# A three-layer decoder on eight cores: one load queue in order of use, table loads at chosen places, low halves on other engines, and a new order of the work

## The chip, the cores and the metric

The kernel runs on the 8 NeuronCores of one Trainium2 chip as one launch. The metric is device time in microseconds (us) of the slowest core. Each core works on 2 of 16 sequences, and no core waits for another; all read the same weights from memory.

## The reference, cut to what matters

For every sequence of 112 rows with 256 features (and a context of 375 rows), three layers follow one another, each added to its input and layer-normalized:

```python
# layer 1: linear attention with random features, then an MLP
q, k, v = split(x @ w_qkv.T);  q_f = elu(q @ proj) + 1;  k_f = elu(k @ proj) + 1      # 16 heads, 64 features each
attn = (q_f @ (k_f.T @ v)) / (q_f @ k_f.sum() + 1e-8)
x1 = layernorm(x + attn @ w_out.T + b_out);  x1 = layernorm(x1 + gelu(x1 @ w1.T + b1) @ w2.T + b2)
x = layernorm(x + x1)
# layer 2: differential attention over the context, 16 heads, two softmaxes each
attn = softmax(q1 @ k1.T) @ v - lam * softmax(q2 @ k2.T) @ v
x = layernorm(x + (rmsnorm(attn) * subln_w * (1 - LAMBDA_INIT)) @ Wp.T + bp)
# layer 3: causal attention with rotary positions, then 8 experts, 2 of them for a row
h = rmsnorm(x);  x3 = x + causal_attention(rope(h @ wqkv.T)) @ wo.T
h = rmsnorm(x3); out = sum over the 8 experts of weight[e] * ((silu(h @ w1[e].T) * (h @ w3[e].T)) @ w2[e].T)
x = layernorm(x + x3 + out)
```

All is float32 in and out.

## The kernel before, in words

**Sequences and stages.** A core's two sequences are called A and B. Each passes through the same chain of stages, and the kernel runs the two chains interleaved so that TensorE has work of one while the other waits. The stages are named, for instance `A.qk0` to `A.qk3` (queries and keys of layer 1), `A.v`, `A.kf` and `A.qf` (features of keys and queries), `ctxT` (transposes of the context), `xk` and `xv` (its keys and values), `first` (scores for the row maxima of the second layer), `mx` (one maximum on VectorE), `scores`, `exp` and `values` (the softmax proper), `out0` to `x3` (the tail of the second layer), `kpT`, `cs`, `cm`, `csm`, `cp`, `cpT`, `cpv` to `h2T` (causal attention), `m0` to `m15` (units of the experts). Units m0 to m4 work on one sequence each in plain float32; m5 to m14 take both sequences together, with weights and inputs each cut into a high and a low half (products of three pairs of halves); m15 is again one sequence.

**The order is written out by hand, as letters.** `MERGE` has one string for each engine; each letter stands for one of the parallel ways (`l` and `L` layer 1 of A and B, `k` and `K` context keys and values, `m` maxima, `s` softmax, `r` and `R` the rest, `g` the experts, `p` the cutting of weights, `t` the cutting of inputs, `c` constants). An engine carries out its stages strictly in that order. `timetable()` (line 326) turns the strings, a cost for each stage, `ARRIVES` (an assumed landing time of each load) and `HOPS` into a global order and into `IDLE`: places where it expects TensorE to stand still, and puts filler products there (`warm`, line 1368: a 128x128 identity times itself into a bank that nobody reads). The assumed costs steer only the order and the fillers; on the chip every engine waits on semaphores.

**Loads.** SyncE's queue (line 628 on) issues x of A, w_qkvT whole (768 KB), x of B, then after two memsets of GpSimd the first four of eight projection blocks (8 KB each), then w_outT, b1, rope, the rows of biases and scales, w1T, w2T and the weights of the later layers. ScalarE's queue (line 986) issues at the same time the other four projection blocks, the first context (375 KB, on 125 partitions), WkT and WvT. The second context is issued by ScalarE when the first has been transposed.

**Around the change in detail.** TensorE's order at the start is `A.xT A.qk0 B.xT A.qk1 A.qk2 A.qk3 A.v B.qk0 B.qk1 A.kf0 A.kf1 A.qf0 A.ctxT0 B.qk2 A.qf1 B.qk3 B.v A.ctxT1 A.kv0 ...`: nothing behind `A.ctxT0` can start until the context has landed. Nine filler products of `warm` run ahead of `A.qk0` (five before the transposes of x, four behind). The causal scores `A.cs0` to `A.cs3` stand between the second softmax of B (`B.scores1`, `B.values1`). The transposed input of the experts (`TT`) is cut by ScalarE (`h2_hi`, line 924) and VectorE (`h2_lo`, line 1308, `TT` minus the high half, both in SBUF); GpSimd meanwhile cuts the weights of the joint experts (line 806: `LOW = raw - high`). ScalarE's function tables are loaded where the compiler finds the first function of another set: ahead of the first copy, ahead of the first GELU (line 876) and ahead of the first softmax exponential (line 903).

```python
                yield f"{AB[u]}.h2_lo"
                dve.wait_ge(h2_hi, u + 1)
                dve.tensor_tensor(XL[:, :, u, :], TT[u][:], XH[:, :, u, :].bitcast(F32), ALU.subtract).then_inc(h2_lo, 1)
```

Of the kernel before, what the change touches and what calls it, by code (L numbers as in the profile page):

```python
# [285 lines left out]
def split_stages():  # L286

    stages = []
    for j in range(E - ALONE):
        q = JOINT[2 * j]  # L290
        free = [f"m{q - 3}.down1"] if j >= 2 else ["B.pv1_sb"] if j == 0 else ["A.weights", "B.pv1_sb"]
        for k in range(PIECES):
# [21 lines left out]
    "A.gelu0": ["B.qf_exp", "lam1"], "A.exp0.0": ["A.scores0.0", "B.gelu1"],  # L314
# [3 lines left out]
ARRIVES = {"A.xT": 4.0, "A.qk0": 6.2, "B.xT": 6.4, "A.kf0": 9, "A.ctxT0": 10, "A.xk0": 11.5, "A.xv0": 11.5,  # L318
           "A.wo": 12.5, "A.x_bias": 17, "A.h0": 18.5, "A.w2_0": 23, "A.xq0": 27, "lam0": 28, "init": 9.7, "A.v_sb": 9.7}
# [47 lines left out]
def together(order, *ways):  # L367
# [15 lines left out]
    norm_a=named(0, NORM), norm_b=named(1, NORM), turned=named(0, TURNED) + named(1, TURNED), split=split_stages())  # L383
WAYS = dict(zip("kKlLmsrRcgnNtp", STAGES))
# [20 lines left out]
def decoder_layer(nc, io, out):  # L405
    with ExitStack() as ctx:
# [185 lines left out]
        wk_loaded, wv_loaded, attn_loaded = sm("wk_loaded"), sm("wv_loaded"), sm("attn_loaded")  # L592
# [26 lines left out]
        def load_proj(engine, heads):  # L619
            proj = io["proj"].rearrange("(c r) d f -> r d c f", c=2)  # L620
            engine.wait_ge(pool_set, 2)
            for r in heads:
                engine.dma_start(PD[HD * r:HD * (r + 1), :, F * r:F * (r + 1)], proj[r]).then_inc(pd_loaded, 16)

        @block.sync
        def _(sp):

            sp.dma_start(X[0][:], io["x"][0, :, :]).then_inc(x_loaded[0], 16)
            sp.dma_start(IN_RAW[:, 0:DC * 3 * D], adjoining(io["w_qkvT"])).then_inc(attn_loaded, 16)
            sp.dma_start(X[1][:], io["x"][1, :, :]).then_inc(x_loaded[1], 16)  # L630
            load_proj(sp, range(4))
# [39 lines left out]
        def _(pool):  # L671
# [125 lines left out]

            def split():
# [9 lines left out]
            pipeline(linear=linear, bias=bias, tail=tail, causal=causal, norm=norm, split=split)  # L808
# [1043 lines left out]
```

## Time and profile before

| what | value |
|---|---|
| runs of the kernel before | 237.68 and 240.75 us, median 239.21 |
| profiled execution, its own time | 239.88 us |
| its span, slowest core (core 5) | 238.2 us; cores 234.6 to 238.2 |
| TensorE busy | 220.1 us (92%) in 1756 products |
| VectorE, ScalarE, GpSimd busy | 135.0, 107.6, 79.8 us |
| DMA | 19.86 MB, mean 83 GB/s |

The span goes from the first to the last instruction of a core; the execution's own time is 1.7 us more. Busy times count overlapping instructions once, and a filler product counts as busy. The granted clock is the share of full speed that the chip gave TensorE: 1.00 is 2.4 GHz, 0.5 is 1.2 GHz.

### The profile page before, as it was taken

Reading aid. Unit: us, or ns where it says so; the run is one execution under the profiler, and the core shown is the slowest. Engines: PE = TensorE matmul, PEld = TensorE weight load, DVE = VectorE, ACT = ScalarE, POOL = GpSimd, SP = SyncE. Lnnn points to the kernel's source line nnn. Section 1 sums busy time; section 2 is a strip of 40 time slices with the busy share of each in tenths; the row PEclk is TensorE's granted clock in tenths of the full one; section 3 lists DMA queues with packets and bytes.
Section 4 is the critical chain, followed back from the end, with each engine's and each line's share of the span. In section 5 each row is a group of like instructions: output and inputs, shape, how many; then the busy total and the mean of one; then the engine's idle time right before and its main releaser. Section 6 shows DMA issues by size and latency. Waiting matters only on the chain.

```text
span 238.2 us, 4372 instructions; the slowest of 8 cores (234.6 to 238.2 us)
## 1 busy us (share of the span) xinstructions
PE 220.1 (92%) x1756; PEld 181.2 (76%) x1756; DVE 135.0 (57%) x311; ACT 107.6 (45%) x197; POOL 79.8 (33%) x107
## 2 busy tenths in 40 slices
PE   7759999899999989999979989999999999999991
PEld 7638879777876656767645767887889999999980
DVE  0220257056796965899934824395395436555643
ACT  0333153753147877445578622346325146566210
POOL 8502012024000030013322455250468328889202
PEclk9985999999999999999999999999999999999999
DMA  6998500000006691060000700000000685200001
GB/s 150 248 257 294 180 10 4 0 0 1 4 0 205 206 324 63 7 257 3 1 3 0 262 5 0 3 0 3 0 0 3 233 297 180 89 3 0 3 0 39
DMA packets 6488, 19.86 MB, mean 83 GB/s; under 512 B 1434, under 2 KB 2906, under 8 KB 5316
## 3 DMA queue, kind: packets, MB, share of 16 engines
q1 hardware_dynamic: 5728, 18.25, 23.6%
q10 hardware_dynamic: 740, 1.33, 2.1%
q8 instruction: 14, 0.23, 0.4%
q14 instruction: 6, 0.05, 0.1%
HBM read 19.35 MB, written 0.23 MB: 82 GB/s over the span
## 4 chain that ended last, share of the span: by engine, by line
PE 67%; DVE 13%; issue 6%; DMA 5%; POOL 5%; ACT 2%; ACTq 1%; POOLq 0%; DVEq 0%
PE psum L1359 36%; PE psum L1762 5%; DMA CTX_RAW<-in_ctx 5%; PE psum L1721 4%; PE psum L1562 4%; DVE MX L1149 4%; PE psum L1600 3%; PE psum L1587 3%; PE psum L1650 3%; PE psum L1374 2%; PE psum L1519 2%; POOL SMX L724 1%; PE psum L1629 1%; DVE QS L1144 1%; POOL SM L724 1%
## 5 line engine op out<-in xcount | busy, mean ns | idle before, releaser
L1149 DVE TENSOR_REDUCE MX<-psum 112x1 f32<-112x375 f32 x64 | 30.9, 540 | 2.2 <-PE psum L1562 1.8
L903 ACT ACTIVATE STAGE<-psum 125x448 f32<-125x448 f32 x48 | 24.1, 543 | 11.3 <-PE psum L1587 10.4
L1359 PE MATMUL psum<-QHL,WH 128*128 128x224 f32 x160 | 27.6, 277 | 0.0
L1359 PEld LDWEIGHTS psum<-QHL,WH 128*128 128x128 f32 x160 | 24.5, 192 | 0.1
L1359 PEld LDWEIGHTS psum<-TT,FF_RAW 128*128 128x128 f32 x192 | 22.8, 192 | 1.6 <-issue 1.0
L1359 PE MATMUL psum<-TT,FF_RAW 128*128 128x112 f32 x192 | 23.8, 276 | 0.0
L722 POOL TENSOR_TENSOR SM<-SM,EPSV 112x1 f32<-112x1 f32 x10 | 1.9, 189 | 64.4 <-DVE SM L1033 55.7
L1328 DVE SCALAR_TENSOR_TENSOR HG<-TH,psum 128x448 f32<-128x448 f32 x16 | 9.9, 621 | 22.0 <-ACT TH L914 22.0
L1562 PE MATMUL psum<-KS,QS 128*112 128x376 f32 x64 | 20.6, 375 | 0.3
L1587 PE MATMUL psum<-QS,KS 128*125 128x448 f32 x48 | 18.6, 425 | 0.2
L914 ACT ACTIVATE TH<-psum 128x448 f32<-128x448 f32 x16 | 8.7, 542 | 19.0 <-PE psum L1359 19.0
L1368 PE MATMUL psum<-ident 128*128 128x128 f32 x98 | 15.5, 308 | 1.6 <-POOL ident L682 1.6
L1368 PEld LDWEIGHTS psum<-ident 128*128 128x128 f32 x98 | 14.0, 218 | 2.7 <-POOL ident L682 1.6
L1562 PEld LDWEIGHTS psum<-KS,QS 128*112 128x112 f32 x64 | 10.4, 175 | 5.4 <-DVE MX L1149 3.0
L806 POOL TENSOR_TENSOR KS<-LATE_RAW,WH 128x1024 fp32r<-128x1024 f32 x6 | 14.2, 2380 | 0.8 <-ACT WH L941 0.8
L1359 PE MATMUL psum<-TT,IN_RAW 128*128 128x112 f32 x96 | 13.3, 290 | 1.2 <-DMA IN_RAW<-in_w_qkvT 1.2
L1359 PEld LDWEIGHTS psum<-TT,IN_RAW 128*128 128x128 f32 x96 | 12.5, 203 | 1.7 <-DMA IN_RAW<-in_w_qkvT 1.5
L837 ACT ACTIVATE KS<-psum,ONEROW 128x752 fp32r<-128x752 f32 x8 | 7.1, 884 | 14.8 <-PE psum L1359 14.7
L1359 PE MATMUL psum<-QHL,KS 128*128 128x224 f32 x48 | 13.2, 274 | 0.0
L1600 PE MATMUL psum<-STAGE,XV 125*32 125x112 f32 x384 | 12.1, 263 | 0.0
L1587 PEld LDWEIGHTS psum<-QS,KS 128*125 128x125 f32 x48 | 8.6, 187 | 4.5 <-ACT STAGE L903 2.7
L782 POOL TENSOR_TENSOR big<-big,SM 112x448 f32<-112x448 f32 x8 | 7.6, 954 | 13.2 <-DVE SM L1241 13.2
(228 smaller groups left out, 494.6 us busy)
## 6 DMA issues: line engine op xcount, KB each, us to landing
FF_RAW<-in_w13P SPq DMA_DIRECT2D x3, 1024.0 KB, 6.2
LATE_RAW<-in_w13P SPq DMA_DIRECT2D x3, 1024.0 KB, 6.1
IN_RAW<-in_w13P SPq DMA_DIRECT2D x2, 1024.0 KB, 8.2
LATE_RAW<-in_e_w2P SPq DMA_DIRECT2D x3, 512.0 KB, 7.4
FF_RAW<-in_w1T SPq DMA_DIRECT2D x1, 1024.0 KB, 16.7
FF_RAW<-in_w2T SPq DMA_DIRECT2D x1, 1024.0 KB, 18.7
KV_RAW<-in_e_w2P SPq DMA_DIRECT2D x2, 512.0 KB, 7.7
CTX_RAW<-in_e_w2P SPq DMA_DIRECT2D x2, 512.0 KB, 9.5
```

The costliest lines, as they stand in the source:

```text
L806: pool.tensor_tensor(low, raw, high.bitcast(F32), ALU.subtract).then_inc(w_lo, 1)
L903: act.activation(PT[g % 2][:, kc, :], SB[u][c][k % len(SB[u][c])][0:KT, 0:G * S], ACT.Exp).then_inc(pt_sb, 1)
L914: act.activation(TH[q % 2][:], PM[:, 2 * (q % 2), 0:EC * S], ACT.Tanh, scale=0.5).then_inc(tanh_sb, 1)
L1149: dve.tensor_reduce(MX[:, h:h + 1], MB[u][h % 3][0:S, 0:SK], AX, ALU.max, negate=True).then_inc(mx, 1)
L1328: dve.scalar_tensor_tensor(HG[q % 2][:], TH[q % 2][:], 1.0, gate, ALU.add, ALU.mult).then_inc(hg_sb, 1)
L1359: ins = pe.matmul(o, l, r, start=(t == 0), stop=(t == len(parts) - 1))
L1368: pe.matmul(PM[:, 3, 0:P], ident[:], ident[:], start=True, stop=True)
L1562: pe.matmul(MB[u][h % 3][0:S, 0:SE], qs[:, g, j, :], KS[u][:, c, g, :], start=True, stop=True).then_inc(s_ps, 1)
L1587: pe.matmul(banks[k % len(banks)][0:KT, 0:G * S], KS[u][:, c, g, kc * KT:(kc + 1) * KT], QS[n % 2][:, g].rearrange("p j q -> p (j q)"), st ...
L1600: ins = pe.matmul(PM[Q * j:Q * (j + 1), 3, g * S:(g + 1) * S], XV[u][:, kc, at:at + Q], PT[g % 2][:, kc, j * S:(j + 1) * S], start=(kc == ...
L1721: ins = pe.matmul(PS[0:S, down_bank(q, u), 0:D], GU[q % 2][:, f * S:(f + 1) * S], weights[:, f, :], start=(f == 0), stop=(f == EC - 1))
L1762: ins = pe.matmul(PS[0:S, down_bank(q, u), 0:D], g, w, start=(h == 0 and n == 0), stop=(h == 1 and n == len(steps) - 1))
```

## The change

**Loads.** SyncE issues, in one queue: x of A, the query and key columns of w_qkvT (512 KB), x of B, its value columns (256 KB, with a semaphore of their own that `A.v` waits on), the first context, WkT, WvT, w_outT, and the rest as before. ScalarE issues the eight projection blocks and nothing else ahead of its stages. One more filler product runs behind the transposes of x.

**Tables.** Two activations on one element (`gelu_set`, `exp_set`) stand in ScalarE's order: a GELU behind `B.qf_exp` and `lam1`, an exponential behind `B.gelu1`.

**Low halves.** That of sequence A is computed by GpSimd behind `B.acc0` and ahead of all weight cutting; that of B stays on VectorE and reads the transposed input from its PSUM bank instead of from SBUF.

**The order.** `ARRIVES` is rewritten, and with it all four strings. On TensorE it now begins `A.xT A.qk0 A.qk1 B.xT A.qk2 A.qk3 A.v B.qk0 B.qk1 A.kf0 B.qk2 B.qk3 A.kf1 A.qf0 B.v A.ctxT0 A.qf1 B.kf0 B.kf1 A.kv0 A.kv1 A.ctxT1 ...`. `B.w2_3` comes ahead of `A.first1` and `B.x2T` among A's first softmax (before, behind nearly all of it). `A.adT` and `A.wp` move behind `B.turn1`, `A.kpT`, `A.qpT` and `A.cs0` to `A.cs3` behind B's last values, and `B.kpT`, `B.qpT`, `B.cs0` and `B.cs1` ahead of `A.h2T` and `m0` (`B.cs2` behind `A.h2T`). On ScalarE `j0.hi0`, `j0.hi1` and `B.adT_sb` come ahead of `A.cp0`; on GpSimd `B.rs_ms` comes ahead of `A.csm0`. Behind `m2` the orders of TensorE are the same.

```diff
+SETS = (("gelu_set", "ACT", 1.5, "B.qf_exp"), ("exp_set", "ACT", 1.5, "B.gelu1"))
...
-    "A.gelu0": ["B.qf_exp", "lam1"], "A.exp0.0": ["A.scores0.0", "B.gelu1"],
+    "gelu_set": ["lam1"], "A.gelu0": ["gelu_set"], "A.exp0.0": ["A.scores0.0", "exp_set"],
-ARRIVES = {"A.xT": 4.0, "A.qk0": 6.2, "B.xT": 6.4, "A.kf0": 9, "A.ctxT0": 10, "A.xk0": 11.5, "A.xv0": 11.5,
-           "A.wo": 12.5, "A.x_bias": 17, "A.h0": 18.5, "A.w2_0": 23, "A.xq0": 27, "lam0": 28, "init": 9.7, "A.v_sb": 9.7}
+ARRIVES = {"A.xT": 4.0, "A.qk0": 6.5, "B.xT": 7.2, "A.v": 8, "A.kf0": 9.5, "A.ctxT0": 11, "A.xk0": 13, "A.xv0": 14,
+           "A.wo": 15, "A.x_bias": 19, "A.h0": 24, "A.w2_0": 28, "A.xq0": 32, "lam0": 21, "init": 9.7, "A.v_sb": 9.7}
...
-    norm_a=named(0, NORM), norm_b=named(1, NORM), turned=named(0, TURNED) + named(1, TURNED), split=split_stages())
+    norm_a=named(0, NORM), sets=SETS, norm_b=named(1, NORM), turned=[*named(0, (TURNED[0], ("h2_lo", "Pool", .55, "h2_hi"))), *named(1, TURNED)], split=split_stages())
...
 MERGE = {
     "PE":
-    "llLllllLLlllkLlLLkllkLllklLlLkLkklLLllkllLllkllLkLkLKlKllKmmLKmmLLmmmKmmKmmKmLmmKmmmmKmmLLmmmLmKmLmmKmmLsmmmsmsmsmsmmsmsmsmms"
...
+    "lllLlllLLlLLllLklLLllkLllkklLlLLkklkllkllkllkllLLkKLKlLllKmmKLmmLLmmmLmmLmmLmmmKmmKmmmLmKLmmKmLmKmKmmmmKmmmsmmmssmmsmmsmssmsL"
...
+        SETS_USED = sb("SETS_USED", [1, 2])
...
-        def load_proj(engine, heads):
-            proj = io["proj"].rearrange("(c r) d f -> r d c f", c=2)
-            engine.wait_ge(pool_set, 2)
-            for r in heads:
-                engine.dma_start(PD[HD * r:HD * (r + 1), :, F * r:F * (r + 1)], proj[r]).then_inc(pd_loaded, 16)
-
-            sp.dma_start(IN_RAW[:, 0:DC * 3 * D], adjoining(io["w_qkvT"])).then_inc(attn_loaded, 16)
+            w_qkv = io["w_qkvT"].rearrange("(p c) n -> p c n", c=DC)
+            sp.dma_start(W["w_qkvT"][:, :, 0:2 * D], w_qkv[:, :, 0:2 * D]).then_inc(attn_loaded, 16)
-            load_proj(sp, range(4))
+            sp.dma_start(W["w_qkvT"][:, :, 2 * D:3 * D], w_qkv[:, :, 2 * D:3 * D]).then_inc(v_loaded, 16)
+            load_ctx(sp, 0)
+            sp.dma_start(KV_RAW[:, 0:DC * D], adjoining(io["WkT"])).then_inc(wk_loaded, 16)
+            sp.dma_start(KV_RAW[:, DC * D:2 * DC * D], adjoining(io["WvT"])).then_inc(wv_loaded, 16)
...
+            def turned(u):
+                if u:
+                    return
+                yield "A.h2_lo"
+                pool.wait_ge(h2_hi, 1)
+                pool.tensor_tensor(XL[:, :, 0, :], TT[0][:], XH[:, :, 0, :].bitcast(F32), ALU.subtract).then_inc(h2_lo, 1)
...
+            def sets():
+                yield "gelu_set"
+                act.wait_ge(consts_set, 1)
+                act.activation(SETS_USED[0:1, 0:1], ident[0:1, 0:1], ACT.Gelu)
+                yield "exp_set"
+                act.activation(SETS_USED[0:1, 1:2], ident[0:1, 0:1], ACT.Exp)
...
-            load_proj(act, range(4, H // 2))
-            load_ctx(act, 0)
-            act.dma_start(KV_RAW[:, 0:DC * D], adjoining(io["WkT"])).then_inc(wk_loaded, 16)
-            act.dma_start(KV_RAW[:, DC * D:2 * DC * D], adjoining(io["WvT"])).then_inc(wv_loaded, 16)
+            act.wait_ge(pool_set, 2)
+            proj = io["proj"].rearrange("(c r) d f -> r d c f", c=2)
+            for r in range(H // 2):
+                act.dma_start(PD[HD * r:HD * (r + 1), :, F * r:F * (r + 1)], proj[r]).then_inc(pd_loaded, 16)
...
-                yield f"{AB[u]}.h2_lo"
-                dve.wait_ge(h2_hi, u + 1)
-                dve.tensor_tensor(XL[:, :, u, :], TT[u][:], XH[:, :, u, :].bitcast(F32), ALU.subtract).then_inc(h2_lo, 1)
+                if not u:
+                    return
+                yield "B.h2_lo"
+                dve.wait_ge(h2_hi, 2)
+                dve.tensor_tensor(XL[:, :, 1, :], PS[:, 2, 0:DC * S].rearrange("p (c q) -> p c q", c=DC), XH[:, :, 1, :].bitcast(F32),
+                                  ALU.subtract).then_inc(h2_lo, 1)
...
-                    warm(4)
+                    warm(5)
...
+                pe.wait_ge(v_loaded, 16)
```

## Rows read from the trace of the kernel before

**Rows 1.** Span and mean granted clock of two of the eight cores.
```profile
core 0: 235.0 us, clock 0.998
...
core 5: 238.2 us, clock 0.986
```

**Rows 2.** The page, the chain that ended last: share by engine.
```profile
PE 67%; DVE 13%; issue 6%; DMA 5%; POOL 5%; ACT 2%; ACTq 1%; POOLq 0%; DVEq 0%
```

**Rows 3.** A wait of TensorE, core 5: who, for whom, us in total, times, longest.
```profile
PE psum L1374 <- DVE X L1127: 1.2, 2, 1.0
```

**Rows 4.** Timeline, core 5, first 24 us: start, us, engine, operation [idle before].
```profile
2.46 1.82 ACTq L623 DMA_DIRECT2D PD_RAW<-in_proj  x4
...
4.32 0.62 ACTq L617 DMA_DIRECT2D CTX_RAW<-in_ctx  x1
...
7.41 0.70 PE L1359 MATMUL psum<-TT,IN_RAW 128*128 128x112 f32 x4 [1.21 <-DMA IN_RAW<-in_w_qkvT]
...
16.80 0.90 PE L1394 MATMUL psum<-ident,CTX_RAW 125*128 125x125 f32 x3 [2.79 <-DMA CTX_RAW<-in_ctx]
...
23.09 0.67 PE L1394 MATMUL psum<-ident,CTX_RAW 125*128 125x125 f32 x3
```

**Rows 5.** Timeline, core 0, the same two context transposes.
```profile
16.66 0.62 PE L1394 MATMUL psum<-ident,CTX_RAW 125*128 125x125 f32 x3 [2.75 <-DMA CTX_RAW<-in_ctx]
...
20.16 0.51 PE L1394 MATMUL psum<-ident,CTX_RAW 125*128 125x125 f32 x3
```

**Rows 6.** Windows, core 5: stretch, busy us of PE, PEld, DVE, ACT, POOL, granted clock, DMA, GB/s.
```profile
16.00:24.00 8.00, 7.21 (x29) 6.14 (x30) 1.21 (x3) 2.23 (x3) 1.42 (x2) 0.57 0.91 290
```

**Rows 7.** Windows, core 0, the same stretch.
```profile
16.00:24.00 8.00, 7.34 (x49) 6.42 (x50) 2.55 (x5) 2.99 (x4) 1.41 (x2) 1.00 0.93 266
```

**Rows 8.** Windows, core 1, the first products.
```profile
8.00:12.00 4.00, 3.96 (x20) 3.92 (x21) 0.39 (x1) 0.06 (x1) 1.36 (x4) 0.57 1.06 266
```

**Rows 9.** DMA issues: transfer, queue, count, KB each, us to landing.
```profile
FF_RAW<-in_w13P SPq DMA_DIRECT2D x3, 1024.0 KB, 6.2
...
IN_RAW<-in_w_qkvT SPq DMA_DIRECT2D x1, 768.0 KB, 6.1
...
PD_RAW<-in_proj ACTq DMA_DIRECT2D x4, 8.0 KB, 4.9
```

**Rows 10.** Timeline, core 5: the table load ahead of the first GELU.
```profile
42.57 1.28 ACT L876 ACT_TABLE_LOAD   x1
...
45.10 1.95 PE L1519 MATMUL psum<-FF_RAW,HT 128*112 128x256 f32 x8 [0.85 <-ACT HT L876]
```

**Rows 11.** Timeline, core 5, TensorE around sequence B's last values and the first expert.
```profile
124.00 0.32 PE L1635 MATMUL psum<-ident,KP 112*128 112x112 f32 x1 [1.19 <-DVE KP L1220]
...
132.98 0.60 PE L1612 MATMUL psum<-ident,PV 128*112 128x128 f32 x4
...
149.58 2.89 PE L1359 MATMUL psum<-TT,FF_RAW 128*128 128x112 f32 x24
...
154.05 1.67 PE L1650 MATMUL psum<-KPT,big 128*112 128x448 f32 x4
```

**Rows 12.** Timeline, core 5: the power on GpSimd in sequence B's tail.
```profile
137.36 2.92 POOL L724 TENSOR_TENSOR SMX<-SMX,MHALF 112x16 f32<-112x16 f32 x1
```

**Rows 13.** Windows, core 5, of line 1368 (filler products) alone.
```profile
130.00:140.00 10.00, 3.90 (x28) 3.44 (x28) 1.00 0.45 159
140.00:150.00 10.00, 3.44 (x27) 3.26 (x26) 1.00 0.01 2
```

**Rows 14.** Timeline, core 5: the low halves on VectorE beside GpSimd.
```profile
171.67 4.67 POOL L806 TENSOR_TENSOR KS<-LATE_RAW,WH 128x1024 fp32r<-128x1024 f32 x2
...
172.93 3.66 DVE L1308 TENSOR_TENSOR QHL<-TT,QHL 128x224 fp32r<-128x224 f32 x1 [0.53 <-ACT QHL L924]
...
177.24 1.98 PE L1721 MATMUL psum<-CTX_RAW,GU 128*112 128x256 f32 x8 [0.20 <-DVE GU L1333]
...
177.91 0.39 DVE L1308 TENSOR_TENSOR QHL<-TT,QHL 128x224 fp32r<-128x224 f32 x1
```

More of the change, by code:

```diff
@@ L391 @@
     "DVE":
-    "lLlclLlllllklllllLckLLcllLlLlLllllLLLLlLmmmmKmmmmmmmKmmmmmmmmmmmmmmmmmmmLmmmmmmmLmmLmmmmLmLLLLLmmmmrrmmmmmmmmmmmmmmmmrmmrrrrm"
-    "mmmrmmrmmmmmmmmmrmrrmmmmmmrrrrrrrRrrrrrRrRRrRRRRRrrRRRrRRrRRRRrRRRRrRrRrRRggrrrrrggrRrRRrgRgtRgRRRgtgRRRgRRRggRRggggggggggggg"
-    "ggggggggggggggggggggggggggggggggngNnN",
+    "lLlcLllllLllkclllllLLkcllllLLlllLlLLLlLLmmmmKmmmmmmmmmmmmmmmmmmKmmLLmLmLLmLmmmmmmmmmmmLmmmLmmmLmmmmmmmmmrmmmmmrmmmmmmrmmrrrmm"
+    "mmrmmmmmmmmmmmmmmmmmmrrrrrrrRrRrrrRRRRRRrrrrrRrrrRRRRRrrRRRrRrRRRRRRRRgrrgRRrrrrrrrrgRrgrRRRRRgggRggRgtgRRRggRRRggggggggggggg"
@@ L395 @@
+    "gggggggggggggggggggggggggggggggngNnN",
     "ACT":
-    "llllLlklkLLcLlLkllkkLklKlLKKLKLmmmmKKsssssssssssmmsmLmsLsssssssssssssmmmmsssssrssssssssmrmmmrssssrssssssrsssrrrrprrrrRrrRrRRg"
-    "RrRRRRRRRgRpRRgRtRtgppgpggggpgpgpggpgpggpgpgpgpgpgggggg",
+    "lllLllLLklkLLcalkllkkkLlKlLKLLamKmmKmKKsssssssLssmmLmsmssssssssssssssssmmmmssssssssssssmmmrmssssssssrssssrsspprRrrrrrrrrRrRrr"
+    "RrRRRRRRgRRRrRtgRpRgRgptggpgggpgpgpgpggpgpgpggpgpgpgggggg",
     "Pool":
-    "llllLllLLLLLlrrrrrrLrrrRRRrrRRRRRRRRpppppppppppppppnN",
+    "lllLLlllLLLLrlrrrLrRrrrrRRRRrrRRRRRRtpppppppppppppppnN",
@@ L591, in decoder_layer @@
         out_mv, out_rstd, normed = sm("out_mv"), sm("out_rstd"), sm("normed")
-        wk_loaded, wv_loaded, attn_loaded = sm("wk_loaded"), sm("wv_loaded"), sm("attn_loaded")
+        wk_loaded, wv_loaded, attn_loaded, v_loaded = sm("wk_loaded"), sm("wv_loaded"), sm("attn_loaded"), sm("v_loaded")
         w1_loaded, w2_loaded = sm("w1_loaded"), sm("w2_loaded")
@@ L806, in split @@
                         pool.tensor_tensor(low, raw, high.bitcast(F32), ALU.subtract).then_inc(w_lo, 1)
-            pipeline(linear=linear, bias=bias, tail=tail, causal=causal, norm=norm, split=split)
+            pipeline(linear=linear, bias=bias, tail=tail, causal=causal, norm=norm, turned=turned, split=split)
         @block.scalar
@@ L983, in causal @@
                 act.activation(small(u, 136, E), small(u, 128, E), ACT.Exp, bias=small(u, 144)).then_inc(s.el_sb, 1)
-            load_proj(act, range(4, H // 2))
-            load_ctx(act, 0)
-            act.dma_start(KV_RAW[:, 0:DC * D], adjoining(io["WkT"])).then_inc(wk_loaded, 16)
-            act.dma_start(KV_RAW[:, DC * D:2 * DC * D], adjoining(io["WvT"])).then_inc(wv_loaded, 16)
-            pipeline(keys, linear, maxima, softmax, tail, causal, nothing, constants, gates=gates, turned=turned, split=split)
+            act.wait_ge(pool_set, 2)
+            proj = io["proj"].rearrange("(c r) d f -> r d c f", c=2)
+            for r in range(H // 2):
+                act.dma_start(PD[HD * r:HD * (r + 1), :, F * r:F * (r + 1)], proj[r]).then_inc(pd_loaded, 16)
+            pipeline(keys, linear, maxima, softmax, tail, causal, nothing, constants, gates=gates, turned=turned, split=split, sets=sets)
         @block.vector
@@ L1792, in pipeline @@
 def pipeline(keys=nothing, linear=nothing, maxima=nothing, softmax=nothing, tail=nothing, causal=nothing, bias=nothing, constants=nothing,
-             gates=nothing, norm=nothing, idle=nothing, turned=nothing, split=nothing):
+             gates=nothing, norm=nothing, idle=nothing, turned=nothing, split=nothing, sets=nothing):
     together(ORDER, keys(0), chain(linear(0), bias(0)), chain(linear(1), bias(1)), keys(1),
              chain(maxima(0), maxima(1)), chain(softmax(0), softmax(1)), chain(tail(0), causal(0)),
-             chain(tail(1), causal(1)), constants(), gates(), norm(0), norm(1), idle(),
+             chain(tail(1), causal(1)), constants(), gates(), norm(0), norm(1), idle(), sets(),
              chain(turned(0), turned(1)), split())
```

6 lines of the change are left out of this document (3 added, 3 removed).

## The prediction

> **What bounds the kernel now.** I read the spans of the cores first. Core 5 ends last with 238.2 us at a granted clock of 0.986, core 0 takes 235.0 at 0.998 [rows 1]: the same program on two cores differs by 3.2 us. Then the chain that ended last, which is TensorE for 67% and DMA for 5% [rows 2]; so the kernel is bound by TensorE's fixed order of work, and the question is where TensorE stands still or works slowly. Then the timeline of the first 24 us. On core 5 TensorE waits 1.21 us for the query, key and value weights, and 2.79 us for the first context, which was issued at 4.32 and lets the transposes go at 16.80, 12.5 us later [rows 4]. Core 0 waits for it as long, 2.75 us [rows 5], so this stall isn't what sets the two apart. What does is the work behind it: from the first half of the context transposes to the second core 0 needs 3.5 us (16.66 to 20.16) and core 5 needs 6.3 (16.80 to 23.09), because between 16 and 24 us core 5 was granted 0.57 of full clock, partly the lower level of 1.2 GHz, and core 0 1.00 [rows 4 to 7]. The spans minus the start of the second half of the transposes are 214.8 us (core 0) and 215.1 (core 5). So whatever is lost or won in the first 23 us reaches the end one for one; later stages have no slack that would swallow it.
>
> The gaps behind that are small: 0.85 us ahead of the second product of the MLP [rows 10], 1.0 at the transposes of B's second-layer input [rows 3], 1.19 ahead of the transposed keys of A's causal attention [rows 11]. The large reserve is hidden by fillers: between B.out1 at 132.98 and the first expert product at 149.58 [rows 11], 16.6 us, line 1368 alone is busy for 3.90 + 3.44 us [rows 13].
>
> **The change, part by part.** All terms are for core 5, against its span of 238.2 us; the execution's own time is 1.7 us more (239.88), and that lies 0.7 us above the median of the runs, 239.21.
>
> *Start.* Now 768 KB land 6.1 us after issue [rows 9] and products begin at 7.41 [rows 4]. 512 KB ahead of everything else but x of A should land after two thirds of that, 4.1 us, up to the whole 6.1: at 5.4 to 7.4 us. The filler product that was added keeps TensorE busy to about 6.4, so I take 6.5: -0.9 us. The eight projection blocks now come from one queue, 0.46 us each (1.82 for four [rows 4]), the last issued near 5.7; landing after 4.9 us [rows 9] it is there at 10.6, while TensorE asks for the features at about 10.3. I charge 0.2: the start is worth -0.7, between -1.0 and +0.3.
>
> *The context's stall.* In the new queue 1367 KB go up to and with the context. At 1024 KB in 6.2 us that is 8.3 us, at 768 KB in 6.1 it is 10.9 [rows 9], so it lands between 9.1 and 11.7; with its old 12.5 us from issue it would be 15.2. TensorE's order now has B's remaining queries, keys and values ahead of it: the old 6.6 us of products (7.41 to 14.0) and 1.9 more from 6.5 on, so it asks at 15.0. The stall of 2.8 goes, 0.2 at worst stays: -2.8. WkT and WvT follow it with 512 KB, some 3 to 4 us, and are wanted only after 20. What lands later than before is covered too: the weights behind them have the same bytes ahead of them as before.
>
> *The clock.* The low stretch on core 5 came directly behind a standstill of 2.79 us [rows 4, 6]. Core 0 stood for 2.75 without it [rows 5, 7], so a standstill allows the fall and doesn't force it; without one I expect no fall. Its price is the difference of the two cores: -2.9 us, between 0 and -3.4 ((1 - 0.57) x 8 us).
>
> *The tables.* The load of 1.28 us that ends directly ahead of the first GELU makes TensorE wait 0.85 [rows 10]. In the new place ScalarE has just finished B's exponentials and waits for layer 1; that idle time hides it, and without it the 0.85 would return. The second load moves out of the way of the first softmax exponential, where TensorE has other products. Two activations on one element cost next to nothing there. Together -0.8, between -1.6 and +0.3 (if they delay A.x1T_sb). The Trainium skill (ScalarE: Activation LUTs, "What ACT_TABLE_LOAD costs") gives 1.28 us for the load and about 1.38 for a drain, 2.66 in all; in these rows the load is followed at once by the activation, so the trace shows the first part alone. By the page's figure this term would be up to 1.4 us larger, by the row it is 0.85.
>
> *The low halves.* VectorE's half of A takes 3.66 us where B's takes 0.39, and the long one lies inside GpSimd's weight cutting, 171.67 to 176.34; TensorE's product behind it then waits 0.20 us [rows 14]. Taking it from VectorE is worth -0.3, between -0.4 and 0, since the unit m3 covers the rest. On GpSimd it delays the weight cutting by some 0.7 us, and the first joint unit comes 7 us later. The Trainium skill (SBUF — State Buffer, "Who interferes with whom") says that a VectorE instruction with two SBUF inputs is held for the whole of a GpSimd instruction that reads SBUF, one with at most one such input is not. By that rule B's half, now from PSUM, stays near 0.4 us beside GpSimd; without it, it could take 2 to 4. TensorE isn't waiting for it either way, so the sum is the same but for those 0.3.
>
> *The new order.* The trace shows only the old one, so I bound it. A's causal chain ran from its transposed keys at 124.00 to m0 at 149.58, 25.6 us [rows 11], beside B's second softmax; now it starts behind B's last values. So the stretch to m0 grows from about 17 us to some 25.6, +8.6. Into it move A.cs0 to A.cs3 and B.cs0 to B.cs2, seven products at 0.84 each (1.67 for two [rows 11]) and 0.7 of transposes, 6.6 us of work that leaves other places. Net +2.0. Against it stand the waits that go: 1.19 for the keys, 1.0 for x of B, whose MLP now ends earlier [rows 3, 11]. Sum -0.2. The bounds: all 6.6 us fit into the present fillers and waits (-6.6 and the 2.2 of waits, I count half: -4.5), or the chains of A and B queue behind each other, B's power of 2.92 us [rows 12] now ahead of A's subtraction on GpSimd, and B.adT_sb ahead of A's exponentials (+5).
>
> Sum: -0.7 - 2.8 - 2.9 - 0.8 - 0.3 - 0.2 = -7.7, core 5 at 230.5. On core 0 without the clock term, 235.0 - 4.8 = 230.2; the two meet, as they should. The slowest of eight will be about 1 us above, by when its loads land: 231.4, 233.1 for a profiled execution, and 232.4 for the median.
>
> **The rivals.**
> 1. *The clock still falls on a core.* Core 1 had 0.57 at 8 to 12 us [rows 8], behind a late landing of the first weights; the later context stall absorbed that (its span is short of core 5's), and now nothing would. Price (1 - 0.57) x 4 = 1.7 us and up to 2.9: 234.1 to 235.3. For it: landing times differ by core. Against: a third fewer bytes ahead of the first product.
> 2. *The order gives part back.* The stretch grows by more, 4 us net: 236.4, within 2%. For it: B's tail now sits ahead of A's softmax on three engines. Against: fillers of 7.3 us are there to take in work.
> 3. *The order gains.* The moved products replace fillers in full: 232.4 - 4 = 228.4. For it: rows 13. Against: A's chain starts 8 us later relative to them.
> 4. *Slower than before.* In-order queues serialize the two chains: ScalarE's B.adT_sb waits for GpSimd's power, A.cp0 behind it, and A.h2T behind B.cs1. If the stretch ran A's 25.6 us and then B's tail of 8 to 20 more, it would be 34 to 46 instead of 17, against 6.6 of moved work: 10 to 22 us lost, 2 us of waits saved, so 241 to 253 with the early gain. The gain is gone from a stretch of 33 us, and the kernel is slower by over 2% from 38. With standstills near 3 us there, a fall of the clock adds 2.9 each. About 247 if it happens.
> 5. *The change doesn't do what it says.* The compiler might place the loads elsewhere, or the single queue deliver the context after 15 us; then 0.8 or 0.2 to 1 us of the gain is missing: 233.3.
>
> **How the numbers follow.** The measurement tells about 2% from no change, 4.8 us: faster is below 234.4, slower above 244.0. Chances: the forecast 0.52 with the fifth rival in it, the first rival 0.16, the second 0.16, the third 0.11, the fourth 0.05. Faster: all of the forecast but 0.02, all of the third, and 0.12 of the first and 0.02 of the second: 0.75. Slower: the fourth, 0.04 of its 0.05. Same: the rest, 0.21. The range goes from the third rival's 228.4 to the second's 236.4: the cases beyond hold less than 2 in 10.
>
> **What would show it.** Right, if in the changed profile the first products begin near 6.5 us, no wait for the context is listed, the clock is 1.00 from 4 to 24 us on every core, the spans of the cores lie within some 1.5 us, table loads are 1.28 us long with no wait of TensorE behind them, no low half takes over 1 us, and m0 starts near 145 us (149.6 less 7.4 of gain ahead of it, and 3.1 of B's causal products now ahead of it). Wrong, if m0 starts at 149 or later, if a wait over 2 us stands in the stretch ahead of it, or if a core has a clock below 0.99.

## The result, and the profile after

The changed kernel takes 242.9 us (median of 11 runs, 240.1 to 244.1), the kernel before 239.1 us beside it (10 runs): a ratio of 1.014, interval 1.009 to 1.019. It was forecast at 232.4 in a range of 228.4 to 236.4, so it is slower by 3.8 us instead of faster by 6.8, and the interval lies above 1 but inside the 2% by which the prediction tells a change from none. The profiled execution took 243.06 us. A few executions of either kernel ran slower than the rest, over 1.5% above the fastest or with one half of the cores over 1% longer; all ratios, and the medians given with the experiments, leave them out.

The spans and clocks of the cores, against [rows 1]:

```profile
core 0: 239.1 us, clock 0.985
core 1: 236.6 us, clock 0.999
core 2: 236.8 us, clock 0.999
...
core 5: 241.3 us, clock 0.985
```

Core 5 is still the slowest, 3.1 us longer than before. The page's chain that ended last, against [rows 2], has a load by name that it had not before:

```profile
PE 74%; DVE 9%; POOL 5%; DMA 4%; ACT 3%; issue 2%; ACTq 1%; POOLq 0%; DVEq 0%
PE psum L1376 38%; PE psum L1580 6%; PE psum L1780 5%; PE psum L1739 4%; DMA PD_RAW<-in_proj 4%; PE psum L1605 4%; PE psum L1537 3%; PE psum L1618 3%; PE psum L1385 2%; PE psum L1391 2%; PE psum L1678 1%; POOL SMX L725 1%; PE psum L1668 1%; ACTq L1002 1%; DVE MX L1163 1%
```

TensorE's waits on core 5 (for whom, for what, us in total, times, longest):

```profile
PE psum L1376 <- DMA PD_RAW<-in_proj: 5.2, 1, 5.2
...
PE psum L1391 <- DVE A L1208: 1.2, 2, 1.1
PE psum L1376 <- DMA IN_RAW<-in_w_qkvT: 1.1, 1, 1.1
PE psum L1653 <- DVE KP L1234: 0.9, 1, 0.9
```

The wait of 2.8 us for the context [rows 4] is gone, and so are the 0.85 us behind the first GELU [rows 10]. In their place TensorE waits 5.2 us for the projections. The timeline of core 5, against [rows 4]:

```profile
2.47 4.32 ACTq L1002 DMA_DIRECT2D PD_RAW<-in_proj  x8
...
7.28 1.15 PE L1376 MATMUL psum<-TT,IN_RAW 128*128 128x112 f32 x8 [1.06 <-DMA IN_RAW<-in_w_qkvT]
...
10.24 1.04 PE L1376 MATMUL psum<-TT,IN_RAW 128*128 128x112 f32 x8
...
16.43 2.05 PE L1376 MATMUL psum<-PD_RAW,HT 128*112 128x512 f32 x2 [5.15 <-DMA PD_RAW<-in_proj]
18.28 1.89 PE L1376 MATMUL psum<-TT,IN_RAW 128*128 128x112 f32 x8
```

The eight issues of ScalarE's queue begin at 2.5 to 6.3 us, and the last thing that the feature products need is there at 16.43. The same product x8 takes 1.04 us at 10.24 and 1.89 at 18.28: behind the standstill TensorE works at half its rate. The windows of core 5, against [rows 6], say the same in the granted clock (columns as there):

```profile
12.00:16.00 4.00, 0.00 (x0) 0.00 (x0) 0.21 (x2) 0.00 (x0) 0.00 (x0) 0.98 1.01 249
16.00:20.00 4.00, 3.57 (x11) 2.51 (x12) 0.00 (x0) 0.00 (x0) 0.00 (x0) 0.50 1.02 273
20.00:24.00 4.00, 4.00 (x16) 2.80 (x16) 0.00 (x0) 2.06 (x3) 0.74 (x2) 0.66 0.76 238
```

What the line of the issues (1002) says of the time from issue to landing, core 5; the eight issues of the kernel before, four in each queue, had 4.7, 4.8 and 5.3 us there, and up to 6.8 on other cores:

```profile
DMA to landing us min/median/max: 5.0/6.3/10.1
```

On the eight cores the slowest block lands 7.6 to 10.1 us after its issue, and seven of them wait for it, 1.8 to 5.2 us; core 2 alone does not. The wait did not cost every core its clock: cores 1 and 4 wait 1.8 and 2.9 us and keep 0.999 and 0.997, core 0 waits 2.6 and has 0.985. Line by line through the kernel: the first product of A's MLP starts at 41.70 on core 5 where it was 38.99 (+2.7, forecast -6.4), and from there to the end another 0.4 us is lost, where the tables, the low halves and the order were to gain 1.3. The signs named for being wrong are there: the first expert product (m0) starts at 157.09 instead of near 145, and four cores have a clock below 0.99.

```profile
157.09 1.04 PE L1376 MATMUL psum<-TT,FF_RAW 128*128 128x112 f32 x8
```

Against 149.58 [rows 11] that is 7.5 us later: 2.7 lost ahead of A's MLP, 3.1 of B's causal products now ahead of m0, and 1.7 more.

### The profile page after: what moved, and what is told of

Its sections match the earlier page's. It is cut to its first block, busy times and chain, and to the rows that moved or that the text cites. A ratio compares the mean times of both kernels' runs of the same rounds, so it can differ in the third digit from the quotient of the medians.

```text
span 241.3 us, 4379 instructions; the slowest of 8 cores (236.3 to 241.3 us)
## 1 busy us (share of the span) xinstructions
PE 221.4 (92%) x1758; PEld 180.9 (75%) x1758; DVE 131.5 (54%) x310; ACT 107.5 (45%) x199; POOL 80.0 (33%) x108
## 4 chain that ended last, share of the span: by engine, by line
PE 74%; DVE 9%; POOL 5%; DMA 4%; ACT 3%; issue 2%; ACTq 1%; POOLq 0%; DVEq 0%
PE psum L1376 38%; PE psum L1580 6%; PE psum L1780 5%; PE psum L1739 4%; DMA PD_RAW<-in_proj 4%; PE psum L1605 4%; PE psum L1537 3%; PE psum L1618 3%; PE psum L1385 2%; PE psum L1391 2%; PE psum L1678 1%; POOL SMX L725 1%; PE psum L1668 1%; ACTq L1002 1%; DVE MX L1163 1%
## 5 line engine op out<-in xcount | busy, mean ns | idle before, releaser
L917 ACT ACTIVATE STAGE<-psum 125x448 f32<-125x448 f32 x48 | 23.9, 545 | 10.8 <-PE psum L1605 10.1
L1580 PE MATMUL psum<-KS,QS 128*112 128x376 f32 x64 | 21.6, 389 | 0.5 <-DVE MX L1163 0.2
L1385 PE MATMUL psum<-ident 128*128 128x128 f32 x100 | 16.2, 305 | 1.6 <-POOL ident L683 1.6
L1376 PE MATMUL psum<-TT,IN_RAW 128*128 128x112 f32 x96 | 12.8, 288 | 1.1 <-DMA IN_RAW<-in_w_qkvT 1.1
L723 POOL TENSOR_TENSOR SMX<-SMX,EPSV 112x16 f32<-112x16 f32 (+1 forms) x4 | 0.9, 232 | 38.0 <-DVE SMX L1202 27.8
L857 ACT ACTIVATE TT<-psum 128x224 f32<-128x224 f32 x12 | 4.3, 357 | 20.5 <-PE psum L1391 20.5
L906 ACT ACTIVATE QS<-psum,HEADS 32x448 fp32r<-32x448 f32 x16 | 9.1, 612 | 7.2 <-PE psum L1586 7.2
```

The costliest lines, as they stand in the source:

```text
L906: ins = act.activation(QS[n % 2][maxrows, :, j, :], MB[u][2][maxrows, 0:G * S].rearrange("p (g q) -> p g q", g=G), ACT.Copy, scale=HEADS[m ...
L917: act.activation(PT[g % 2][:, kc, :], SB[u][c][k % len(SB[u][c])][0:KT, 0:G * S], ACT.Exp).then_inc(pt_sb, 1)
L1376: ins = pe.matmul(o, l, r, start=(t == 0), stop=(t == len(parts) - 1))
L1385: pe.matmul(PM[:, 3, 0:P], ident[:], ident[:], start=True, stop=True)
L1580: pe.matmul(MB[u][h % 3][0:S, 0:SE], qs[:, g, j, :], KS[u][:, c, g, :], start=True, stop=True).then_inc(s_ps, 1)
```

## The experiments

All ratios are to the kernel before on the same chip; its median was 238.0 us for experiments 1 to 4, 237.6 for 5, 6, 9 and 10, 238.0 for 7, 8, 11 and 12, and 238.6 for 13 and 14. "Blocks" are the eight projection blocks. A calm core is one that waits little for loads and keeps its clock.

**1. Four blocks back on SyncE's queue.** The changed kernel, blocks 0 to 3 issued by SyncE behind x of B, 4 to 7 by ScalarE.

```diff
             sp.dma_start(X[1][:], io["x"][1, :, :]).then_inc(x_loaded[1], 16)
+            (SyncE: the loop over blocks, range(4))
-            for r in range(H // 2):
+            for r in range(4, H // 2):
```

> The changed kernel with the eight projection blocks shared out again, four on SyncE's queue behind x of B and four on ScalarE's; all else as changed. Theory T1 (turns): the small packets of ScalarE's queue each wait for a turn behind large ones of SyncE's, so eight blocks in one queue take twice as long; halved, the last block lands before 11 us, no wait of TensorE for the projections over 1 us, clock 1.00 to 24 us on most cores, 235 to 236.5 us. Rival T2 (bytes): the blocks are late because of the bytes that the early loads move, whatever their number in a queue; ScalarE's four still land near 14 to 16 us, 241 to 243 us. Rival T3 (order): the loss is in the new order, so 241 to 243 us even where the wait goes.

235.8 us (235.4 to 236.2, 4 runs), ratio 0.988 (0.982 to 0.995): 7.1 us less than the changed kernel, 6.2 by the ratios, by one placement. No core waits for blocks or context; ScalarE's four land after at most 4.3 us on core 5. Spans 232.2 to 234.0, clocks 0.995 and more.

```profile
6.85 1.15 PE L1380 MATMUL psum<-TT,IN_RAW 128*128 128x112 f32 x8 [0.22 <-DMA IN_RAW<-in_w_qkvT]
...
10.43 1.12 PE L1380 MATMUL psum<-IN_RAW,TT 128*112 128x256 f32 x4 [1.31 <-DMA IN_RAW<-in_w_qkvT]
...
12.26 1.02 PE L1380 MATMUL psum<-PD_RAW,HT 128*112 128x512 f32 x2
```

That is core 5's timeline in this kernel: the features start at 12.26 instead of 16.43, at full rate. The value columns cost 1.31 us now, a wait that I had not booked.

**2. The new loads alone**, on the kernel before (eight blocks on ScalarE's queue, old order, tables and low halves).

```diff
-            load_proj(sp, range(4))
-            load_proj(act, range(4, H // 2))
+            (SyncE: value columns, context, WkT, WvT; ScalarE: range(H // 2))
```

> The kernel before with the new loads alone (all eight blocks on ScalarE's queue), old order, tables and low halves. T1 and T2: TensorE waits 2 to 5 us for the projections at its first features, none for the context, 239 to 242 us. T3: the loads are a gain, 233 to 236 us.

241.7 us (3 runs), ratio 1.011 (1.002 to 1.020). Every core waits 1.6 to 4.9 us for the blocks, none for the context. The loads by themselves make the kernel slower, in the old order as in the new (experiment 3).

**3. All but the new loads.** The changed kernel with the loads of before.

```diff
-            sp.dma_start(W["w_qkvT"][:, :, 0:2 * D], w_qkv[:, :, 0:2 * D]).then_inc(attn_loaded, 16)
+            sp.dma_start(IN_RAW[:, 0:DC * 3 * D], adjoining(io["w_qkvT"])).then_inc(attn_loaded, 16)
```

> The changed kernel with the loads of before (w_qkvT whole, four blocks on each queue, context, WkT and WvT on ScalarE's). T1 and T2: no wait for projections, the context asked for at about 15 us lands near 16.8, so a wait near 1.8 us; 237 to 240 us. T3: 241 us or more.

237.8 us (10 runs), ratio 0.996 (0.991 to 1.000). No wait for blocks, and none for the context either: I expected 1.8 us of it, and the new order alone, which asks for it later, covers it. So the new queue isn't needed to lose the context's wait.

**4. The new loads with split blocks, on the kernel before.**

```diff
-            for r in range(H // 2):
+            for r in range(4, H // 2):
```

> The kernel before, its order kept, with the new loads and the blocks shared out over both queues. T1: neither the projections nor the context make TensorE wait over 1 us, 232 to 235 us. T2: as the loads alone, 239 to 242. T3: below e1 by what the order costs, 5 us or more; T1 gives 0 to 3 us between e1 and this one.

237.2 us (7 runs, 235.6 to 238.7), ratio 0.994 (0.989 to 1.000), not the 232 to 235 that I expected. In the old order TensorE still asks early for the context (waits of 2.4, 1.4 and 0.7 us on cores 4, 5 and 6), and on core 3 it waits 3.3 us in all for the columns of w_qkvT. The calmest cores, 0 and 2, take 231.4 us.

**5. All eight blocks on SyncE's queue**, none on ScalarE's, else the changed kernel. This tells two explanations apart: that the blocks lose against the large transfers of the other queue, or that the eighth is issued too late.

```diff
             sp.dma_start(X[1][:], io["x"][1, :, :]).then_inc(x_loaded[1], 16)
+            (SyncE: the loop over blocks, range(H // 2))
```

> The changed kernel with all eight projection blocks on SyncE's queue behind x of B, none on ScalarE's. Theory T1 (turns between two queues): in one queue they keep their place, so though the last is issued near 6.1 us as in the changed kernel it lands within about 5 us, before 11 us, and TensorE waits under 1 us for it; 235 to 237 us, even though the value columns and the context are issued 3.7 us later. Rival T2 (late issue): what counts is that the last block is issued at 6 us and not at 4, wherever; then it lands near 15 us as in the changed kernel, wait 3 us or more, 240 to 243 us.

235.9 us (10 runs), ratio 0.992 (0.989 to 0.994). They are issued at 2.5 to 5.8 us, nearly as late as in the changed kernel, and no core waits for them (for the columns of w_qkvT, 0.3 to 2.0 us). From the blocks' line on core 5:

```profile
L632 SPq DMA_DIRECT2D PD_RAW<-in_proj x8: 421/422/425, 2.5 to 5.8; - x8
...
DMA to landing us min/median/max: 2.4/2.9/3.5
```

At most 3.5 us instead of 10.1 (3.5 to 4.5 over the cores) from nearly the same issue time: the lateness of the issue falls as a cause.

**6. More small rows ahead of them.** The changed kernel with b1 and the rotary table (18 KB in 240 rows) issued by ScalarE ahead of its eight blocks.

```diff
+            act.dma_start(B1[:], io["b1"]).then_inc(rows_loaded, 16)
+            act.dma_start(ROPE[:], io["rope"]).then_inc(rows_loaded, 16)
```

> The changed kernel with the loads of b1 and rope (18 KB in 240 rows of 32 and 128 bytes) moved from SyncE's queue to ScalarE's, ahead of the blocks. T1 (turns): some 15 more small packets on each DMA engine ahead of the blocks' 16, so the last block lands 5 to 9 us later than in the changed kernel, the wait for the projections grows from 2 to 5 us to 8 us or more, 246 to 252 us. T2 (late issue): 0.9 us later at most, 242 to 244.5 us.

243.6 us (2 runs), ratio 1.023 (1.016 to 1.031). The last block lands after 9.7 to 11.7 us; the wait grows by 3.9 us on core 0 and not at all on core 5. That is less than the first theory said (246 to 252 us); the time lies where its rival, the late issue, had it, which experiment 5 rules out. So a price for every row ahead isn't shown.

**7. Little beside them.** All eight on ScalarE's queue as in the changed kernel, but SyncE waits for them behind x of B before it issues the value columns and the rest. Only x of A and B and the query and key columns travel beside them.

```diff
             sp.dma_start(X[1][:], io["x"][1, :, :]).then_inc(x_loaded[1], 16)
+            sp.wait_ge(pd_loaded, 16 * (H // 2))
```

> The changed kernel with its eight blocks all on ScalarE's queue, but SyncE waits, behind x of B, until all eight have landed before it issues the value columns, the context and everything else. So the blocks travel beside at most the query and key columns and x of B. T1 (they land late because they share the 16 engines with large transfers of the other queue): the last block lands 3.5 to 6 us after its issue, instead of 10.1, no wait for the projections above 1 us; but the value columns and the context are late by some 4 to 5 us, so TensorE waits for those, 1 to 4 us, and the whole takes 238 to 243. T2 (ScalarE's queue is itself slow with eight blocks): still 8 to 10 us to landing and a wait of 2 to 5 us for the projections, 245 to 250.

242.1 us (1 run beside 238.0), as the first theory said. The blocks' line on core 5:

```profile
L1003 ACTq DMA_DIRECT2D PD_RAW<-in_proj x8: 410/443/451, 2.5 to 5.7; - x8
...
DMA to landing us min/median/max: 2.4/3.0/3.8
```

Same queue, same eight transfers, and 3.8 us at most (3.5 to 4.4 over the cores) where it was 10.1. So it is what travels beside them in the other queue that holds them up, and ScalarE's queue isn't slow in itself. The price has moved: TensorE waits 1.7 to 4.1 us for the value columns, on all eight cores.

**8. Six on ScalarE's queue, two on SyncE's.**

```diff
+            (SyncE: range(6, H // 2))
-            for r in range(H // 2):
+            for r in range(6):
```

> The changed kernel with six blocks on ScalarE's queue and the last two on SyncE's behind x of B. With eight on ScalarE's queue the last landed up to 10.1 us after issue, with four 4.3 to 4.8. T1 (each block on ScalarE's queue is held up by the larger transfers it meets, so the landing of the last grows with their number): 6 to 8 us to the landing of the last, a wait for the projections of 0 to 2.5 us, and 236.5 to 240. T2 (only the full eight exceed some limit, or four and six behave alike): 4.3 to 5 us, no wait, 235.5 to 236.5.

238.0 us (1 run beside 238.0). The last block lands after 6.3 to 9.1 us over the cores, six of which wait 0.3 to 1.8 us. Four blocks 3.5 to 4.4 us, six 6.3 to 9.1, eight 7.6 to 10.1: it grows with the number in that queue, and with it goes the issue of the last (3.9, 4.8 and 6.3 us), beside which more of the large loads are on their way; these two are not told apart here.

**9. Without the two table activations** (split blocks, new order).

```diff
-            pipeline(..., split=split, sets=sets)
+            pipeline(..., split=split)
```

> The kernel e1 (changed, blocks on both queues) without the two activations that load the function tables; the compiler places the loads as before. Prediction's term: 0.8 us more than e1, the second product of the MLP waiting 0.8 to 1.3 us behind the load. Rival: the load is covered elsewhere in the new order, no difference (under 0.3 us).

237.4 us (12 runs), ratio 0.998 (0.995 to 1.001): 1.5 us above experiment 5, on the same chip, and 1.6 above experiment 1. TensorE waits behind the GELU again, on every core:

```profile
PE psum L1534 <- ACT HT L887: 1.0, 1, 1.0
```

**10. Both low halves on VectorE from SBUF** (split blocks, new order).

```diff
-                dve.tensor_tensor(XL[:, :, 1, :], PS[:, 2, 0:DC * S].rearrange("p (c q) -> p c q", c=DC), ...)
+                dve.tensor_tensor(XL[:, :, u, :], TT[u][:], XH[:, :, u, :].bitcast(F32), ALU.subtract).then_inc(h2_lo, 1)
```

> The kernel e1 with both low halves of the expert inputs on VectorE from SBUF, as before, A's behind m2.hg. Prediction's term: one low half is held for 2 us or more beside GpSimd, but TensorE waits at most 0.4 us more, so 0 to 0.4 us over e1. Rival: the held instruction delays VectorE's queue enough for a wait of TensorE over 1 us.

240.9 us (9 runs), ratio 1.011 (1.007 to 1.015); by the profiles of the slowest cores +2.9 us, 236.9 against 234.0, where I had 0 to 0.4. The timeline of core 5, against [rows 14]:

```profile
169.81 4.00 DVE L1319 TENSOR_TENSOR QHL<-TT,QHL 128x224 fp32r<-128x224 f32 x1
171.21 2.35 POOL L811 TENSOR_TENSOR KS<-LATE_RAW,QS 128x1024 fp32r<-128x1024 f32 x1
...
174.40 3.31 PE L1733 MATMUL psum<-CTX_RAW,GU 128*112 128x256 f32 x8 [2.43 <-DVE GU L1344]
```

A's half is as long as in [rows 14] (4.00 against 3.66), but what follows isn't: 2.43 us of waiting instead of 0.20, and the product behind it takes 3.31 us where experiment 1 has 1.89. The granted clock from 174 to 178 us is 0.61 here and 1.00 there. The wait is the same on all eight cores.

**11. New loads and new order alone** (split blocks, old tables, old low halves).

> The changed kernel with split blocks, without the two activations and with both low halves on VectorE from SBUF as before (A's behind m2.hg), so new loads and new order alone. T1 (parts add in the new order): 235.8 + 1.5 + 3.3 = 240.6, between 240 and 242.5, and so slower than the kernel before by 1 to 2% though its start is better: the new order without the two others loses some 3 us. T2 (the two costs cover each other in part, since a later start of the tail hides the table load): 238.5 to 239.5. In both a wait of TensorE of over 2 us behind VectorE's gate outputs in one of the first expert units, and a wait of about 1 us behind the first GELU.

241.9 us (6 runs), ratio 1.013 (1.009 to 1.018), in the range that the sum of 9 and 10 gave. Both waits are there on every core, 1.0 us behind the GELU and 2.9 to 3.0 behind VectorE. The edit is that of 9 and 10 together.

**12. All but the new order** (split blocks, the four strings of before with the moved stages put in).

```diff
-    "lllLlllLLlLLllLklLLllkLllkklLlLLkklkllkllkllkllLLkKLKlLllKmmKLmmLLmmmLmmLmmLmmmKmmKmmmLmKLmmKmLmKmKmmmmKmmmsmmmssmmsmmsmssmsL"
+    "llLllllLLlllkLlLLkllkLllklLlLkLkklLLllkllLllkllLkLkLKlKllKmmKLmmLLmmmKmmKmmKmLmmKmmmmKmmLLmmmLmKmLmmKmmLsmmmsmsmsmsmmsmsmsmms"
```

> The changed kernel with split blocks (235.8 us in the earlier runs), but with the strings and assumed landing times of the kernel before, so with all of the change but its new order: the two one-element activations stand behind B.qf_exp and B.gelu1, A's low half on GpSimd behind B.acc0. The question is whether the new order gains by itself. T1 (tables and low halves are worth in the old order what the trace of before shows as waits behind them, 0.85 and 0.20 us; what they were worth in the new order, about 1.5 and 3.3, comes from the order leaving them uncovered): 238.0 less 1.1, 236.5 to 237.2, and the new order is worth 1 us net with everything beside it. T2 (they are worth the same in either order): 238.0 less 4.8, 233 to 234, and the new order costs 2 to 3 us. No wait for the projections above 0.5 us in either case.

235.0 us (6 runs), ratio 0.987 (0.982 to 0.992), between the two forecasts. The cores tell more than the median: 3, 5 and 7 take 230.5 to 230.7 us, cores 0 and 1 take 234.0 and 235.3 behind waits for the context of 1.0 and 2.7 us. Against the 231.4 of the calm cores in experiment 4 the tables and low halves are worth 0.7 to 0.9 us of span in the old order, as [rows 10, 14] had it; in the new one the fastest core of a run takes 4.6 us more without them on average (experiment 11 against 1). The ratios give more in both, 1.9 and 6.0 us, with the differences between cores in them.

**13. New order up to A.x1T, old order behind it**, all else as in 12.

> h1 (all of the change but its order, blocks split) with the changed kernel's order up to A.x1T on TensorE and the matching places on the other engines, and the order of the kernel before from there on. In h1 the calm cores took 230.5 to 230.7 us of span and the slowest 235.3, behind a wait for the context of 1.0 us; in e1, with the new order throughout, no core waited for the context and the cores took 232.2 to 234.0. T1 (the new order's start removes the context's wait, its tail costs 2 to 3 us): no context wait on any core, spans of 230 to 232.5, clock 0.995 and more on every core, 232 to 233.5 for the median. T2 (the cores' differences come from elsewhere, for instance from the landing of the query and key columns, or the start order costs what it saves): spans up to 234 or more, 235 us, as h1.

234.5 us (6 runs), ratio 0.984 (0.979 to 0.988), the fastest of the study. No core waits for the context, and the spans are 230.6 to 233.0 at clocks from 0.994, as the first theory had it but for a core; the median is 1 us above its forecast. Against experiment 12 the ratio can't be told apart, so what the start of the new order gains is seen in the context's wait alone. That its tail costs is seen on every core (see *The order* below).

**14. The same with all eight blocks on SyncE's queue.**

```diff
-            (ScalarE: range(4, H // 2))
+            (SyncE: range(H // 2))
```

> j1 with all eight projection blocks on SyncE's queue and none on ScalarE's. If only their lateness matters, the same time as j1 within 0.5 us (e1 and f1 differed by 0.06 us). If the two queues' competition also delays the first context or the weights behind it, up to 1 us faster; if the longer issue on SyncE delays the context, up to 1 us slower, with a wait for the context of 0.5 to 2 us on some core.

234.8 us (6 runs), ratio 0.986 (0.981 to 0.990): the same as 13 within 0.5 us, as expected, with spans of 231.4 to 232.5. The waits for the columns of w_qkvT are longer, 1.0 to 2.3 us against 0 to 1.2, and the fastest core takes 0.8 us more; the slowest core, which sets the time, doesn't show it.

## Why the prediction was wrong

**The step that failed** is in *Start*: "the last issued near 5.7; landing after 4.9 us it is there at 10.6", for which I charged 0.2 us. The issue time was nearly right (6.3 in the changed kernel, 5.7 to 5.8 in experiments 5 and 7). The 4.9 us came from a row in which ScalarE's queue held four blocks [rows 9], on one core, and I carried it over to eight, beside a queue that now held everything large. It measured up to 10.1 us, and TensorE stood for 1.8 to 5.2 us on seven cores. Experiments 1, 5 and 7 show it three ways: with fewer blocks there, with none there, or with little beside them, the wait is gone, and in the two that leave the other loads alone the time is 7 us less (6.2 and 5.3 by the ratios). None of the five rivals held this step. It turns the sign, but doesn't bring the forecast in: with the wait gone the kernel is 1.2% and 0.8% faster than before (experiments 1 and 5), where 2.8% was forecast. The rest, 4 to 5 us, is spread over the terms below and the step from a core to the median.

The Trainium skill (DMA: Bandwidth & Descriptors, "Queues, rings and completion order") says that each of the DMA engines takes turns between the queues it has work for, a packet at a time. The runs agree with it in direction: 2.9 us (median) inside SyncE's own queue, 3.0 in ScalarE's with SyncE held, 6.3 in ScalarE's beside a full one. A fixed price for each turn isn't shown; experiment 6 speaks against a simple one.

**The clock** (-2.9) rested on there being no standstill. With a new one in the same place core 5 was granted 0.50 and 0.66 from 16 to 24 us. In experiment 1, without it, the lowest core has 0.995. The reasoning held, its condition didn't. My first rival, slow products behind a late landing of the first weights, came true in its effect: core 2 waits for no block and still takes 236.8 us, though its granted clock reads 0.999.

```profile
8.28 2.05 PE L1376 MATMUL psum<-TT,IN_RAW 128*128 128x112 f32 x8 [1.65 <-DMA IN_RAW<-in_w_qkvT]
10.12 0.58 PE L1391 MATMUL psum<-ident,X 112*128 112x112 f32 x2
10.50 1.92 PE L1376 MATMUL psum<-TT,IN_RAW 128*128 128x112 f32 x8
12.20 1.91 PE L1376 MATMUL psum<-IN_RAW,TT 128*112 128x256 f32 x4
```

In that timeline of core 2 the first products come 1.0 us later than on core 5 and take nearly twice as long until 14 us; it is 3.3 us behind the same core in experiment 1 by then. Why the granted clock doesn't show it stays open.

**The context's wait** (-2.8) went, as forecast; experiment 3 shows that the new order is enough for it, and 4 and 12 that the new queue alone is not.

**The first products** were to begin at 6.5 and began at 7.28 (6.85 in experiment 1): 512 KB landed after 6.0 us, hardly sooner than 768 KB. In experiment 1 they landed after 5.6. A third fewer bytes gained 0.1 to 0.6 us, not 0.9, and the value columns then cost 0 to 1.3 us that I had not booked.

**The tables** (-0.8): the wait of 0.9 to 1.0 us goes, which is the row's price. Removing them costs some 1.5 us in the new order; the other 0.5 isn't explained.

**The low halves** (-0.3) were mis-sized for the new order: some 3 us by the spans. I took what the row shows in the old order, where unit m3 covers the long half. In the new order A's half falls closer to the gate products, and a wait of 2.4 us appears, with a slow stretch behind it. In the old order 0.7 to 0.9 us for both edits together was about right. The Trainium skill (SBUF — State Buffer, "Who interferes with whom") was weighed here, and the runs agree with it: beside GpSimd's cutting a half with two inputs in SBUF took 3.7 to 4.0 us, and in experiment 1 B's half, read from PSUM inside GpSimd's instruction, 0.39:

```profile
173.33 2.35 POOL L818 TENSOR_TENSOR KS<-LATE_RAW,QS 128x1024 fp32r<-128x1024 f32 x1
174.88 0.38 ACT L942 ACTIVATE QHL<-TT 128x224 fp32r<-128x224 f32 x1
175.29 0.39 DVE L1328 TENSOR_TENSOR QHL<-psum,QHL 128x224 fp32r<-128x224 f32 x1
```

**The order** (-0.2) costs instead. Experiments 12 and 1 differ in the order alone, with the fillers that follow from it. From A's second MLP product to the last gate product ahead of the joint units TensorE takes this long on core 3, first in 12, then in 1:

```profile
37.35 1.96 PE L1541 MATMUL psum<-FF_RAW,HT 128*112 128x256 f32 x8
...
169.95 1.89 PE L1743 MATMUL psum<-CTX_RAW,GU 128*112 128x256 f32 x8
```

```profile
38.19 1.98 PE L1541 MATMUL psum<-FF_RAW,HT 128*112 128x256 f32 x8
...
172.16 1.89 PE L1743 MATMUL psum<-CTX_RAW,GU 128*112 128x256 f32 x8
```

That is 132.6 and 134.0 us. All eight cores of experiment 1 have the 134.0, seven of experiment 12 the 132.6 (core 0 133.9), and all eight of experiment 13, with the old order there, the 132.6; the changed kernel has 134.0 (core 5: 46.63 to 180.63). So the new order costs 1.4 us behind the first layer, inside the bounds I gave (-4.5 to +5); the other 0.8 us between the two kernels on core 3 is there before, in landings of the first loads among others. It is not serialization (rival 4): from B.out1 to the first expert product it took 24.7 us in the changed kernel, where I had 25.6. Of the two waits that were to go, 2.2 us, the 1.0 for x of B went, but the keys of A's causal attention still cost 0.93, and new ones came, 0.9 us behind ScalarE's `STAGE` and 0.8 behind VectorE's `big`. One more part can be seen in the timelines. A.cpv0 and A.cpv1, first in experiment 12 (core 5):

```profile
131.14 0.96 PE L1693 MATMUL psum<-big,CV 112*32 112x448 f32 x8
```

and in the changed kernel, where B.h1T stands between them:

```profile
146.29 0.95 PE L1689 MATMUL psum<-big,CV 112*32 112x448 f32 x4
147.17 0.49 PE L1391 MATMUL psum<-ident,XN 112*128 112x112 f32 x2
147.59 0.95 PE L1689 MATMUL psum<-big,CV 112*32 112x448 f32 x4
```

Side by side the eight products take 0.96 us, and four alone take 0.95, so apart they take 1.9. They write 32 rows each; that this is why they overlap with each other is not tested. It accounts for 0.9 us of the 1.4. The fillers between 125 and 150 us shrank by 1.3 us from experiment 12 to 1 (7.34 to 6.01 on core 3), not by the 6.6 of work moved in.

**The sum.** 230.5 us was forecast for a core, and the calm cores of experiments 12 and 13 take 230.5 to 230.7. That is partly chance: they gain what the terms for context, clock, tables and low halves say, without the cost of the order's tail. The step from a core to the median was another miss: in experiment 13 the slowest core lies 2.4 us above the fastest, where I allowed 1.

## What to carry to other kernels

A landing time belongs to the company its transfer travels in: a small, urgent load on a queue of its own, beside a queue of large ones, can land three times later than in line behind them (10.1 us against 3.5), so put it in line in order of use. Price an edit where the new order puts it, since cover read from the old trace (here a unit behind the low half) moves with the order. When several edits come together, ask first for the one wait that would undo all of them.

## What the runs showed of the hardware

- The same eight loads of 8 KB took at most 3.5 us in the busy queue, 3.8 in the other with nothing beside it, and 10.1 in the other beside the busy one (core 5).
- Behind a wait of 1.65 us on core 2 the first products took 2.05 and 1.92 us instead of 1.15 and 1.06, while the windows give a granted clock of 1.00 there. The lengths of equal products showed a slow stretch that this column did not.
- Eight products that write 32 rows each took 0.96 us side by side, as long as four of them alone (0.95), and 1.9 when another stage stood in the middle.
